# Layer norm and transpose of three cross-attention stages, moved out of their loops into a stage of their own ahead of each

**Trace summary.** One profiled execution on the slowest core, in us unless ns is written; L12 is line 12 of the kernel. 1 busy time (PEld: TensorE's weight loads), 2 busy tenths in 40 slices (PEclk: granted clock), 3 DMA queues, 4 the chain that ended last, 5 costly groups with the idle time before them and its releaser, 6 DMA issues. The chain is left out here.

```text
span 4480.1 us, 120532 instructions
## 1 busy us (share of the span) xinstructions
PE 3517.0 (79%) x44658; PEld 2454.9 (55%) x44662; DVE 2798.7 (62%) x7126; ACT 2349.8 (52%) x5817; POOL 2433.9 (54%) x2753
## 2 busy tenths in 40 slices
PE   7999779999997289793885999975399995866736
PEld 5666556666665166462663666643166664443424
DVE  6888756666665423574344888845678886734635
ACT  6777545555554044581223777732377774634613
POOL 6666566666664433673335666642166664805633
PEclk9999989999999599895997999986599998977958
DMA  2111100000000122101221111000011111000023
GB/s 65 35 35 35 66 17 10 5 7 10 10 2 7 53 75 66 39 5 53 74 62 45 35 35 35 30 7 7 14 32 35 34 35 49 3 1 6 3 77 89
DMA packets 90220, 145.81 MB, mean 33 GB/s; under 512 B 9984, under 2 KB 66432, under 8 KB 89344
## 3 DMA queue, kind: packets, MB, share of 16 engines
q1 hardware_dynamic: 79616, 119.72, 8.4%
q0 software_dynamic: 10240, 20.99, 1.5%
HBM read 109.61 MB, written 31.06 MB: 31 GB/s over the span
## 5 line engine op out<-in xcount | busy, mean ns | idle before, releaser
L2036 POOL TENSOR_TENSOR t_cross_E<-t_cross_E,t_cross_inverse 128x1028 f32<-128x1028 f32 x128 | 243.4, 1902 | 167.7 <-DVE t_cross_inverse L2308 167.7
L2036 POOL TENSOR_TENSOR e_cross_E<-e_cross_E,e_cross_inverse 128x1028 f32<-128x1028 f32 x128 | 243.3, 1901 | 162.1 <-DVE e_cross_inverse L2308 162.1
L2036 POOL TENSOR_TENSOR a_cross_E<-a_cross_E,a_cross_inverse 128x1028 f32<-128x1028 f32 x128 | 243.3, 1901 | 158.2 <-DVE a_cross_inverse L2308 158.2
L2894 PE MATMUL l_psum<-l_ffn_w,l_hidden 128*128 128x128 f32 x1536 | 218.0, 285 | 30.8 <-POOL l_hidden L2768 30.7
L2894 PEld LDWEIGHTS l_psum<-l_ffn_w,l_hidden 128*128 128x128 f32 x1536 | 190.6, 192 | 68.3 <-POOL l_hidden L2768 41.9
L2887 PE MATMUL l_psum<-l_hT,l_ffn_w 128*128 128x512 f32 x384 | 202.8, 631 | 1.0 <-ACT l_hT L2951 0.9
L2296 DVE TENSOR_REDUCE t_cross_negtop<-t_cross_psum 128x2 f32<-128x514 f32 x256 | 165.4, 688 | 51.6 <-PE t_cross_psum L2110 49.7
L2296 DVE TENSOR_REDUCE e_cross_negtop<-e_cross_psum 128x2 f32<-128x514 f32 x256 | 165.1, 686 | 43.9 <-PE e_cross_psum L2105 43.3
L2296 DVE TENSOR_REDUCE a_cross_negtop<-a_cross_psum 128x2 f32<-128x514 f32 x256 | 165.1, 686 | 42.3 <-PE a_cross_psum L2105 41.7
L2768 POOL TENSOR_TENSOR l_hidden<-l_hidden,l_less 128x512 f32<-128x512 f32 x96 | 120.0, 1272 | 92.1 <-ACT l_hidden L2975 92.1
L2747 POOL TENSOR_SCALAR l_normed<-inner,l_moments,l_rstd 128x128 f32<-128x128 f32 x192 | 160.4, 847 | 14.8 <-POOL l_rstd L2741 14.8
(11 more groups left out here) (756 smaller groups left out, 11724.1 us busy)
## 6 DMA issues: line engine op xcount, KB each, us to landing
a_cross_context<-context SPq DMA_DIRECT2D x32, 546.0 KB, 3.5
e_cross_context<-context SPq DMA_DIRECT2D x32, 546.0 KB, 3.5
t_cross_context<-context SPq DMA_DIRECT2D x32, 546.0 KB, 3.5
u_moe_all_weights<-pack_u_moe SPq DMA_DIRECT2D x1, 5633.0 KB, 16.7
slots<-l_blank SPq DMA_DIRECT2D x6, 832.0 KB, 12.1
a_moe_x_slots<-slots SPq DMA_DIRECT2D x26, 192.0 KB, 3.0
slots<-a_moe_y_slots SPq DMA_DIRECT2D x26, 192.0 KB, 2.1
c_moe_x_slots<-slots SPq DMA_DIRECT2D x26, 192.0 KB, 2.9
```

Source lines behind the costliest of these rows:

```text
L2036: pool.tensor_tensor(E[:, n % N], E[:, n % N], spread(inverse[:, n % 4], SK, 2), ALU.mult).then_inc(s_unit, 1)
L2894: last = pe.matmul(psum[:, D_BANK, t * P:(t + 1) * P], hidden[:, f, t * P:(t + 1) * P], c.ffn((NF + f) * P), start=(f == 0 and t == 0), st ...
```

**Old kernel.**

- time, median of 3 runs: 4474.75 us (4472.3 to 4482.12)
- the profiled execution: 4482.12 us, span 4480.1 us
- mean granted clock of TensorE: 0.893
- busy share PE, DVE, ACT, POOL: 79%, 62%, 52%, 54%
- granted clock in 0-508, 2390-2900, 3230-3745 us (the cross-attention stages `a_cross`, `e_cross`, `t_cross`, about): 1.00, 0.97, 0.97

**Reference program.**

```python
def _layernorm(x, axis=-1, eps=1e-05):
    m = jnp.mean(x, axis=axis, keepdims=True)
    v = jnp.var(x, axis=axis, keepdims=True)
    return (x - m) / jnp.sqrt(v + eps)

def _L0_xattn_ref(xq, xkv, Wq, Wkv, Wout, bout):      # HIDDEN 128, NUM_HEADS 16, HEAD_DIM 8
    q = (xq @ Wq.T).reshape(B, SQ, NUM_HEADS, HEAD_DIM)
    kv = (xkv @ Wkv.T).reshape(B, SKV, 2, NUM_HEADS, HEAD_DIM)
    k, v = (kv[:, :, 0], kv[:, :, 1])
    att = jax.nn.softmax(jnp.einsum('bxhd,byhd->bhxy', q, k) * scale, axis=-1)
    x = jnp.einsum('bhxy,byhd->bxhd', att, v).reshape(B, SQ, H)
    return x @ Wout.T + bout

x = x + _L0_xattn_ref(_layernorm(x, axis=-1), ctx_1024, ...)
```

**Change tried.** The three cross-attention stages no longer normalise and transpose their own tiles. Before each of them the program runs `front` with `hT_all` as output, and the queries of a tile are projected straight from its 128 columns of `hT_all`. The buffers, semaphores and waits of the interleaved norm go, and the prologue of each stage is shorter.

```diff
--- before.py
+++ after.py
@@ -1910,8 +1910,7 @@
-def cross_attention(core, name, weights, context, scale, mask=None):
-
+def cross_attention(core, name, weights, hT_all, context, scale, mask=None):
@@ -1938,9 +1937,6 @@
         v_last = sc.sb("v_last", [LAST, 2, P])
         bq = sc.sb("bq", [P, 1])
         bo = sc.sb("bo", [P, P])
-        stats, moments = sc.sb("stats", [P, 2, 6]), sc.sb("moments", [P, 2, 2])
-        rstd = sc.sb("rstd", [P, 2, 2])
-        centred, normed, hT = [sc.sb(n, [P, 2, P]) for n in ("centred", "normed", "hT")]
         qT = sc.sb("qT", [P, 2, P])
         q_heads = sc.sb("q_heads", [P, 2, BPT, J, S])
         E = sc.sb("E", [P, N, G, SK])
@@ -1966,9 +1962,6 @@
         s_vl, s_v_last, s_last_of = sc.sem("vl"), sc.sem("v_last"), sc.sem("last_of")
         s_el, s_E_last, s_alone, s_begun = sc.sem("el"), sc.sem("E_last"), sc.sem("alone"), sc.sem("begun")
         s_picked, s_aT = sc.sem("picked"), sc.sem("aT")
-        s_stats, s_moments, s_var, s_rstd = sc.sem("stats"), sc.sem("moments"), sc.sem("var"), sc.sem("rstd")
-        s_centred, s_normed, s_turned, s_hT = sc.sem("centred"), sc.sem("normed"), sc.sem("turned"), sc.sem("hT")
-        passed = sc.sem("passed")
         s_out, s_base, s_done = sc.sem("out"), sc.sem("base"), sc.sem("done")
         block = sc.open_block()
 
@@ -2017,20 +2010,6 @@
                 pool.tensor_tensor(q_heads[:, t % 2], spread(qT[:, t % 2].rearrange("p (b s) -> p b s", s=S), J, 2),
                                    spread(spread(in_group, BPT, 1), S, 3), ALU.mult).then_inc(s_heads, 1)
 
-            def norm(i, t):
-                u, at = t % 2, i * 2 + t
-                pool.wait_ge(s_moments, at + 1)
-                pool.tensor_tensor(rstd[:, u, 0:1], moments[:, u, 1:2], core.const("eps5")[:, 0:1], ALU.add).then_inc(s_var, 1)
-                pool.tensor_tensor(centred[:, u:u + 1], x_tile(i, t), moments[:, u, 0:1].unsqueeze(2).to_broadcast([P, 1, P]),
-                                   ALU.subtract).then_inc(s_centred, 1)
-                pool.wait_ge(s_var, at + 1)
-                pool.tensor_tensor(rstd[:, u, 1:2], rstd[:, u, 0:1], core.const("mhalf")[:, 0:1], ALU.pow).then_inc(s_rstd, 1)
-                if tile_exists(i, t - 2):
-                    pool.wait_ge(s_turned, at - 1)
-                pool.wait_ge(s_centred, at + 1)
-                pool.wait_ge(s_rstd, at + 1)
-                pool.tensor_tensor(normed[:, u], centred[:, u], rstd[:, u, 1:2].to_broadcast([P, P]), ALU.mult).then_inc(s_normed, 1)
-
             def unit(i, n):
                 pool.wait_ge(s_inv, i * N + n + 1)
                 pool.tensor_tensor(E[:, n % N], E[:, n % N], spread(inverse[:, n % 4], SK, 2), ALU.mult).then_inc(s_unit, 1)
@@ -2056,13 +2035,9 @@
                     heads(i, t + 1)
                 if n % 4 == 0 and tile_exists(i, t - 1):
                     last_weights(i, t - 1)
-                if n % 4 == 0 and tile_exists(i, t + 2):
-                    norm(i, t + 2)
                 if n % 4 == 2 and tile_exists(i, t):
                     base(i, t)
 
-            norm(0, 0)
-            norm(0, 1)
             heads(0, 0)
             pool.wait_ge(s_bo, 1)
             turns(pool, step)
@@ -2075,12 +2050,9 @@
                 pe.wait_ge(s_mask_ready, 2)
 
             def queries(i, t):
-                pe.wait_ge(s_hT, i * 2 + t + 1)
-                pe.matmul(psum[:, V_BANK, SIDE], w("wq"), hT[:, t % 2], start=True, stop=True).then_inc(s_qp, 1)
-
-            def turn_normed(i, t):
-                pe.wait_ge(s_normed, i * 2 + t + 1)
-                pe.transpose(psum[:, V_BANK, BESIDE], normed[:, t % 2], ident).then_inc(s_turned, 1)
+                tile = (i * 2 + t) * P
+                source = hT_all[:, tile:tile + P] if isinstance(tile, int) else hT_all[:, bass.ds(tile, P)]
+                pe.matmul(psum[:, V_BANK, SIDE], w("wq"), source, start=True, stop=True).then_inc(s_qp, 1)
 
             def project_keys(i, n):
                 pe.wait_ge(s_ctx[n % N // 4], i * 16 + n // N * 16 + 16)
@@ -2138,13 +2110,9 @@
                         pe.wait_ge(s_E_last, i * 2 + t)
                         pe.matmul(psum[:, V_BANK, SIDE], v_last[:, (t - 1) % 2], E_last[:].rearrange("p b s -> p (b s)"),
                                   start=True, stop=True).then_inc(s_alone, 1)
-                    if tile_exists(i, t + 2):
-                        turn_normed(i, t + 2)
                 if n % 4 == 3:
                     if tile_exists(i, t - 1):
                         pe.wait_ge(s_begun, i * 2 + t)
-                    if tile_exists(i, t + 2):
-                        pe.wait_ge(s_hT, i * 2 + t + 3)
                     if tile_exists(i, t):
                         pe.matmul(psum[0:LAST, V_BANK, SIDE], ctx_sb[:, t % 2, BPT * SK:], w("wv"),
                                   start=True, stop=True).then_inc(s_vl, 1)
@@ -2189,12 +2157,9 @@
                 if exists(i, n - 3):
                     values(i, n - 3)
 
-            turn_normed(0, 0)
             queries(0, 0)
+            project_keys(0, 0)
             pe.wait_ge(s_q, 1)
-            turn_normed(0, 1)
-            project_keys(0, 0)
-            pe.wait_ge(s_hT, 2)
             project_values(0, 0)
             turns(pe, step)
 
@@ -2206,12 +2171,6 @@
             def queries(i, t):
                 act.wait_ge(s_qp, i * 2 + t + 1)
                 act.activation(qT[:, t % 2], psum[:, V_BANK, SIDE], ACT.Identity, bias=bq[:], scale=scale).then_inc(s_q, 1)
-
-            def turned(i, t):
-                act.wait_ge(s_turned, i * 2 + t + 1)
-                if tile_exists(i, t - 2):
-                    act.wait_ge(s_qp, i * 2 + t - 1)
-                act.activation(hT[:, t % 2], psum[:, V_BANK, BESIDE], ACT.Copy).then_inc(s_hT, 1)
 
             def side_out(i, n):
 
@@ -2223,8 +2182,6 @@
                     if tile_exists(i, t - 3):
                         act.wait_ge(s_out, i * 2 + t - 2)
                     act.activation(aT[:, (t - 1) % 2], psum[:, V_BANK, SIDE], ACT.Copy).then_inc(s_begun, 1)
-                if n % 4 == 2 and tile_exists(i, t + 2):
-                    turned(i, t + 2)
 
             def keys(i, n):
                 act.wait_ge(s_kp, i * N + n + 1)
@@ -2261,25 +2218,13 @@
                 if exists(i, n + 1):
                     values_out(i, n + 1)
 
-            turned(0, 0)
             queries(0, 0)
-            turned(0, 1)
             keys(0, 0)
             values_out(0, 0)
             turns(act, step)
 
         @block.vector
         def _(dve):
-            def statistics(i, t):
-                u, at = t % 2, i * 2 + t
-                if tile_exists(i, t - 2):
-                    gate(dve, s_centred, at - 1, passed)
-                dve.bn_stats(stats[:, u], x_tile(i, t)).then_inc(s_stats, 1)
-                gate(dve, s_stats, at + 1, passed)
-                dve.bn_aggr(moments[:, u], stats[:, u]).then_inc(s_moments, 1)
-
-            statistics(0, 0)
-            statistics(0, 1)
             arrived(dve)
             dve.tensor_scalar(bq[:], w("bq"), scale, None, ALU.mult).then_inc(s_ready, 1)
             dve.wait_ge(s_bvp, 1)
@@ -2352,8 +2297,6 @@
                     pick(i, n // 4 - 1, (2, 3))
                 if exists(i, n - 1):
                     reciprocals(i, n - 1)
-                if n % 4 == 0 and tile_exists(i, n // 4 + 2):
-                    statistics(i, n // 4 + 2)
                 if exists(i, n - 2):
                     first_half(i, n - 2)
                 if n % 4 == 1 and tile_exists(i, n // 4 - 1):
@@ -3144,7 +3087,8 @@
             return at
 
         def cross(name, scale, mask=None):
-            cross_attention(core, name, name, context, scale, mask)
+            front(core, name + "_front", lambda n: None, hT_all)
+            cross_attention(core, name, name, hT_all, context, scale, mask)
 
         def quantised():
             front(core, "q_front", lambda n: None, hT_all)
```

**Effect.** Change in run time: +1.2%.

| | before | after |
|---|---|---|
| time, median | 4476.34 us (4472.3 to 4482.12, 4 runs) | 4534.07 us (4516.8 to 4539.53, 4 runs) |
| the profiled execution | 4482.12 us, span 4480.1 us | 4530.94 us, span 4529.1 us |
| mean granted clock of TensorE | 0.893 | 0.893 |
| instructions of ScalarE, GpSimd, VectorE | 5817, 2753, 7126 | 5745, 2417, 7222 |
| GpSimd busy | 2433.9 us | 2329.9 us |

The changed kernel is slower: ratio 1.0117, 95% interval 1.0099 to 1.0137, or +52 us (44 to 61); the two medians in the table lie 57.7 us apart, and over all 22 runs on record the changed kernel's median is 4530.4 us. The two profiled executions, at the same mean clock, differ by 49.0 us.

What follows compares the result with a forecast made beforehand. The prediction took ScalarE to set the pace inside the cross-attention stages. Three fronts at 72.7 us, less 15.4 for the loops and 5 for the starts, gave +52 us on 4474.75 us: 4527 us, range 4514 to 4537.

Steps and rivals of the forecast that it cites:

- The price of a front: Serial norm stage ahead of each cross-attention stage: 24.2 us each, boundary to the next stage included; three cost 72.7 us.
- What the loop gives back: Cross-attention loops: without the hT copy ET starts 0.16 us earlier per tile, 5.1 us per stage, 15 us for three.
- Freed gaps buy nothing: Cross-attention loops: gaps freed on VectorE, GpSimd and TensorE gain no time while ScalarE leads.
- The rival: Cross-attention loops: norm also delays GpSimd and TensorE, removal gives back 24 us a stage; faster 0.02, within 0.2% 0.02.
- waits of tenths: Cross-attention loops: GpSimd and TensorE wait only tenths, so giving back 0.75 us of each 16 us tile is unlikely.
- The starts: Cross-attention starts: queries no longer wait for transpose and hT copy; about 1.5 us a stage, together about 5 us.
- half of a table load: First cross-attention stage's start: its 1.3 us table load moves into the front, half hidden.
- The sum: Whole kernel: 72.7 - 15.4 - 5 = +52 us on 4474.75 us, giving 4527 us; slower 0.96.

**Why the prediction was right.**

The main cause of the slowdown is that the norm and transpose of 32 tiles, which had run in gaps of the loop, became a serial stage of 24.2 us three times, while the loops gave back only what one ScalarE copy had cost them (15.4 us) and the stages' starts another 6.5 us. With the three fronts added and nothing taken out the kernel took 4551.13 us against 4480.77 (ratio 1.0167, 1.0145 to 1.0190; +75 us by the ratio, +70 between the medians); with the norm taken out of the loops and no fronts it took 4461.37 us (-18 us, ratio 0.9960, 0.9944 to 0.9976); the whole change measured +52 us (ratio 1.0117, 1.0099 to 1.0137).

- **The price of a front.** The forecast took 24.2 us from the same function ahead of the quantised FFN, from its first operation to the first of the next stage, 72.7 us for three. Measured by the same two points: 24.35, 24.20 and 24.2 us. Counting to the next stage's first operation was what made it fit: the work ends after 22.9 us in the first front (13.93 to 36.79), and 1.5 us is the step into the next block. In the fronts VectorE is busy 18.2 us, and it does more than before: in the loops it had only the statistics, and GpSimd applied the norm.
- **What the loop gives back.** The forecast was 0.16 us per tile, the time from the start of the `hT` copy to the start of `ET`, not the copy's own 0.32 us, because ScalarE's instructions overlap in the timeline. Measured 0.16 to 0.17 us per tile, all of it in the one step that had held the copy (4.07 to 3.90 us), 15.4 us over the three loops, as forecast.
- **Freed gaps buy nothing.** It was forecast that the relief of VectorE, GpSimd and TensorE would not show. A kernel that dropped only the copy and kept the interleaved statistics, norm and transposes ran two of the three loops at the full pace of the changed kernel (15.63 and 15.64 us per tile) and took 4533.05 us, ratio 1.0128, where the changed kernel has 1.0117. In the third loop, with the mask, the pace was 15.90 instead of 15.85 us: there TensorE stood 0.06 us behind ScalarE, a small second share that the forecast did not have.
- **The rival.** The strongest way to "not slower" was that the interleaved norm delays GpSimd and TensorE so much that taking it out gives back 24 us a stage. With the norm out and no fronts the kernel gained 18 us in all, 6 a stage. The forecast called this unlikely for "waits of tenths" in its rows, which show one such wait, 0.19 us on TensorE, and nothing of GpSimd; the reason is sounder in the trace before, where GpSimd stood idle for VectorE's reciprocals for 91.5 us in 57 waits between 2500 and 2800 us. The 4473 us of that rival should be about 4470: its own numbers cancel but for the 5 us of the starts.
- **The starts.** Forecast about 5 us: 1.5 us a stage and half of a table load. Measured 2.84, 1.60 and 2.04 us, 6.5 us in all, less 0.15 us by which the front with the table load is longer than the others. The load's worth in the first start depends on what else has gone: 1.3 us where only the fronts were added (9.13 to 7.82 us), 0.83 us where the norm was out of the stage (7.12 without a front, 6.29 with it). By the latter the shorter path gave 2.0, 1.6 and 2.0 us a stage, so it was the 1.5 that was too small, and the half of the load came out about right. In the third stage 0.3 us of the 2.0 is the mask that was ready sooner. Of the load itself the Trainium skill ("ScalarE: Activation LUTs", section "What ACT_TABLE_LOAD costs") says that the instruction takes about 1283 ns whatever set it loads; the trace agrees with 1.28 us.
- **The sum.** 72.7 - 15.4 - 5 gave 4527 us; the median was 4534.07 us, in the range 4514 to 4537. By the profiled executions the change is worth 49.0 us of span, by the sum of its parts 50.9 us. That these lie so close is in part luck: about 2.8 us of the gain stood in the first 20 batches of the second cross-attention stage (81.3 us before, 77.7 after), where TensorE's mean granted clock was 0.92 before and 0.97 after, and stretches with the same code before and after changed by +6.9, -3.9 and -2.9 us and all but cancelled.

What stays open is a few microseconds of scatter in stages whose code the change doesn't touch. The routed experts `a_moe` lasted 241.4 us in the trace before and 246.8 after; with the fronts added and nothing taken out, with the norm out and no fronts, and with only the copy out of the loops they lasted 239.5, 240.4 and 239.3 us. In the same order `retention` lasted 142.5, 138.0, 146.5, 141.1 and 136.9 us, with TensorE's granted clock at 0.85, 0.87, 0.79, 0.85 and 0.89. Two of these stretches, in rows of the same kind (stretch, its length, busy time and instructions of PE, PEld, DVE, ACT and POOL, granted clock, DMA share, GB/s), first before:

```profile
2938.00:3081.00 143.00, 116.50 (x3344) 71.48 (x3344) 61.40 (x144) 56.83 (x91) 67.09 (x89) 0.85 0.01 3
```

and with the fronts added and nothing taken out:

```profile
2979.00:3126.00 147.00, 123.81 (x3344) 75.29 (x3344) 61.74 (x144) 56.81 (x91) 67.01 (x89) 0.79 0.01 3
```

The same 3344 matmuls keep TensorE busy for 116.5 us at a granted clock of 0.85 and for 123.8 us at 0.79, while the other engines' busy times stay. The times of one kernel lie up to 23 us apart, and they too go with the mean granted clock: of the changed kernel's 22 runs on record the fastest, 4516.8 us, had 0.896 and the slowest, 4539.53 us, 0.888. What made `a_moe` 5 us longer in one trace, at 0.96 beside 0.97, stays open. Because of this scatter the loops are compared by their own intervals.

**What to carry to other kernels.**

Work that runs in the gaps of a pipelined loop costs the loop only what of it stands on the pacing engine, measured from start to start of that engine's instructions; moved into a stage of its own it costs the full span of that stage, its boundary included. Before taking such work out of a loop, price both from the trace: the slot on the pacing chain here was 0.16 us a tile, the stage 0.76 us a tile (24.2 / 32). When one engine's link is removed, look for the next one: here, in the stage whose scores have a mask matmul more, TensorE stood 0.06 us behind.

**What the runs showed of the hardware.**

A ScalarE copy of 128x128 f32 out of PSUM shows as 0.32 us but held up the next instruction by only 0.16 us, from start to start; taking it out moved the loop by 0.16 to 0.17 us, so the start-to-start time is its price.

TensorE's granted clock reads 0.50, which is the 1.2 GHz level, all through the second and third front. Before the second TensorE had been idle for 57.3 us; before the third it had idled 6.13 us of every 10. The 32 transposes, with 8.93 us busy there, are as slow in the first front (8.92 us), where the profile's row reads 1.00, and one of them takes 0.42 us where the same transpose takes 0.33 us in the loop at 1.00. The trace holds no clock record before 46.9 us, so a reading of 1.00 at the very beginning of a launch is not to be relied on; the busy time of known matmuls tells more. The Trainium skill ("TensorE: Matmul & The Clock Gate", section "What's actually happening") gives 1.2 GHz as the idle or cold level of the engine; by that rule the first front ran cold too, and its busy time agrees. In a front this costs little, as it is VectorE that is waited for: TensorE is busy for 8.93 us of 24.2.
